# An audio tower on one core: stores of 127 rows in two transfers, the last group in pairs of samples

### What does this kernel compute?

```python
h = _L0_tok_ref(x, ..., 4, 2)                       # (64, 127, 192)
h = h + _L0_attn_ref(_layernorm(h, axis=-1), ...)
h = h + _L0_ffn_ref(_layernorm(h, axis=-1), ...)
# in the last: y = sum over experts e of cw[t, e] * w2[e] @ (silu(w1[e] x) * (w3[e] x)), plus the shared expert
return h                                            # (64, 127, 192), f32
```

### What does the change do?

The 127 rows of each store are cut into rows 0 to 111 and rows 112 to 126, one transfer each, both issued by SyncE one after the other. Groups 0 to 14 are stored as before four samples at a time. Group 15 is stored in two parts of two samples; a new semaphore, `last_acc`, is raised by VectorE after the second and after the fourth accumulation of the very last expert, in place of `acc_done`. So there are 34 transfers instead of 16.

```diff
-            for g in range(NG):
+            def store(first, count):
+
+                for rows in (slice(0, 112), slice(112, P)):
+                    sp.dma_start(out[first:first + count, rows, :].rearrange("b p d -> p b d"),
+                                 res[rows, first:first + count, :]).then_inc(s["stored"], 16)
+
+            for g in range(NG - 1):
 
                 sp.wait_ge(s["acc_done"], E * (g + 1) + NG)
-                sp.dma_start(out[TB * g:TB * g + TB, :, :].rearrange("b p d -> p b d"),
-                             res[:, TB * g:TB * g + TB, :]).then_inc(s["stored"], 16)
+                store(TB * g, TB)
                 copy_last_block(NG + 3 + g)
-            sp.wait_ge(s["stored"], 16 * NG)
+            for half_ in range(2):
+                sp.wait_ge(s["last_acc"], half_ + 1)
+                store(B - TB + 2 * half_, 2)
+            sp.wait_ge(s["stored"], 2 * 16 * (NG + 1))
...
                     ins = dve.scalar_tensor_tensor(r, y, weight, r, ALU.mult, ALU.add)
-                ins.then_inc(s["acc_done"], 1)
+                    if n == NE * NG - 1 and b % 2:
+                        ins.then_inc(s["last_acc"], 1)
+                if n < NE * NG - 1:
+                    ins.then_inc(s["acc_done"], 1)
```

More of the change, by code:

```diff
@@ L254, in audio_tower @@
             "gate_tanh", "gate_step", "ranks_started", "h1_psum", "h3_psum", "silu_done", "inner_done",
-            "inner_hi_done", "inner_lo_done", "y_psum", "acc_done", "stored",
+            "inner_hi_done", "inner_lo_done", "y_psum", "acc_done", "last_acc", "stored",
         )}
```

### What did one profiled run look like?

The page is one execution under the profiler, slowest core; times in us unless marked ns, Lnnn a source line. Parts: engine busy times, 40 slices in busy tenths (PEclk is TensorE's granted clock), DMA queues, the critical chain, the costliest instruction groups (busy, mean ns, idle before and its releaser), DMA issues.

```text
span 1075.8 us, 27231 instructions
## 1 busy us (share of the span) xinstructions
PE 988.9 (92%) x8608; PEld 685.3 (64%) x8608; DVE 801.8 (75%) x2549; ACT 695.8 (65%) x1722; POOL 570.4 (53%) x964
## 2 busy tenths in 40 slices
PE   2569999999999999999998899999999999999991
PEld 2457677787787777778765445556555565565651
DVE  5457888888888888888887399777677777776772
ACT  0157888889888889989998544444444444544441
POOL 2375666777776676776753434434444344443440
PEclk9999999999999999999999799999999999999996
DMA  7244555555555555555533010000000000000000
GB/s 246 82 112 128 136 152 142 156 146 151 156 146 148 150 146 151 152 149 150 144 90 88 15 21 14 7 21 21 22 20 18 18 18 20 20 20 21 20 18 18
DMA packets 87277, 92.84 MB, mean 86 GB/s; under 512 B 32640, under 2 KB 78304, under 8 KB 86880
## 3 DMA queue, kind: packets, MB, share of 16 engines
q1 hardware_dynamic: 87136, 91.10, 31.7%
HBM read 43.79 MB, written 6.24 MB: 47 GB/s over the span
## 4 chain that ended last, share of the span: by engine, by line
PE 75%; DVE 8%; DMA 4%; SPq 4%; issue 3%; ACT 3%; POOL 0%; ACTq 0%; DVEq 0%; POOLq 0%
PE tok_b L1113 15%; PE s_bank L1113 12%; PE pool_b L1113 9%; PE max_b L1113 8%; PE lat_b_ L1113 7%; PE q_bank L1113 6%; PE ctx_b L1260 5%; PE ctx_b L1113 4%; PE turn_b L1113 4%; DMA q_b<-max_hlT 3%; SPq L307 2%; PE pool_b L1158 2%; DVE res L981 2%; PE turn_b L1271 2%; SPq L315 1%
## 5 line engine op out<-in xcount | busy, mean ns | idle before, releaser
L479 POOL TENSOR_TENSOR q_b<-q_b,q_a 128x254 f16<-128x254 f32 x288 | 186.4, 668 | 259.2 <-ACT q_a L670 258.6
L670 ACT ACTIVATE q_a<-q_b 128x254 f16<-128x254 f32 x288 | 115.7, 415 | 111.0 <-DVE q_b L969 111.0
L898 DVE TENSOR_REDUCE row_max<-max_b 127x4 f32<-127x508 f32 x192 | 130.5, 680 | 58.3 <-PE max_b L1113 57.9
L1113 PE MATMUL tok_b<-w_tok_s,xT 96*128 96x192 f32 (+1 forms) x512 | 123.8, 370 | 29.4 <-DMA xT<-in_x_t 25.8
L618 ACT ACTIVATE stage<-s_bank,exp_scale 127x508 f32<-127x508 f32 x192 | 129.6, 675 | 7.3 <-PE s_bank L1113 6.0
L969 DVE SCALAR_TENSOR_TENSOR q_b<-lat_b_,inner_scale,q_a 128x254 f32<-128x254 f32 x144 | 62.7, 477 | 89.5 <-ACT q_a L659 89.2
L659 ACT ACTIVATE q_a<-tok_b,power 128x508 f32<-128x508 f32 x72 | 49.2, 683 | 107.0 <-PE tok_b L1113 107.0
L1113 PEld LDWEIGHTS tok_b<-w_tok_s,xT 96*128 96x128 f32 (+1 forms) x512 | 89.5, 208 | 43.3 <-issue 23.1
L387 POOL TENSOR_TENSOR wins<-wins,win_e 127x768 f32<-127x768 f32 x64 | 93.8, 1465 | 11.7 <-ACT win_e L533 11.7
L1113 PE MATMUL s_bank<-q_a,lat_a 128*127 128x508 f16 x192 | 78.3, 408 | 11.9 <-DMA q_b<-max_hlT 5.8
L891 DVE TENSOR_TENSOR q_lows<-q_bank,q_pair 128x254 f16<-128x254 f32 x192 | 79.9, 416 | 11.5 <-ACT q_pair L598 8.8
(11 more groups left out here) (185 smaller groups left out, 3049.1 us busy)
## 6 DMA issues: line engine op xcount, KB each, us to landing
wins<-in_x SPq DMA_DIRECT2D x64, 384.0 KB, 3.5
q_a<-q_pair SPq DMA_DIRECT2D x256, 95.2 KB, 2.2
xT<-in_x_t SPq DMA_DIRECT2D x64, 192.0 KB, 3.0
q_b<-q_lows SPq DMA_DIRECT2D x128, 95.2 KB, 2.2
out<-res SPq DMA_DIRECT2D x16, 381.0 KB
z2T<-in_w SPq DMA_DIRECT2D x2, 1728.0 KB, 8.9
q_pair<-z2T SPq DMA_DIRECT2D x32, 63.5 KB, 2.3
score<-score SPq DMA_DIRECT2D x64, 1.0 KB
```

The lines of the kernel that those rows point to most:

```text
L479: pool.tensor_tensor(inner_lo[:, half_, part], inner[:, half_, part], inner_hi[:, half_, part], ALU.subtract).then_inc(s["inner_lo_done"], 1)
L670: act.activation(inner_hi[:, half_, part], inner[:, half_, part], ACT.Copy).then_inc(s["inner_hi_done"], 1)
L898: dve.tensor_reduce(row_max[:, n % 2, :].rearrange("p (a q) -> p q a", a=2)[:, 2 * u:2 * u + 2, :], max_bank[0:P, 0:UW].rearrange("p (q a ...
L1113: return pe.matmul(out_, lhsT, rhs, start=start, stop=stop)
```

### How fast was the old version?

| what | value |
| --- | --- |
| time, median of 3 runs | 1077.6 us (1076.0 to 1078.02) |
| time of the profiled execution | 1077.6 us |
| its span | 1075.8 us |
| TensorE busy | 988.9 us (92%) |
| VectorE busy | 801.8 us (75%) |
| ScalarE busy | 695.8 us (65%) |
| GpSimd busy | 570.4 us (53%) |
| hardware DMA queue, share of 16 engines | 31.7% |
| stores of `res` | 16 of 381.0 KB |

### Did it help?

The kernel now needs 1.6% less time.

| what | before | after |
| --- | --- | --- |
| time, median of 6 runs | 1077.15 us (1073.76 to 1078.5) | 1058.78 us (1055.99 to 1062.34) |
| profiled execution: time, span | 1077.6, 1075.8 us | 1056.18, 1054.4 us |
| TensorE busy | 988.9 us | 985.4 us |
| VectorE busy | 801.8 us | 801.5 us |
| stores of `res` | 16 of 381.0 KB | 15 of 336.0 and 15 of 45.0, 2 of 168.0 and 2 of 22.5 KB |

The kernel before has three more runs here than in the table ahead of the change. The ratio is 0.9839 (95% interval 0.9817 to 0.9861). Of 1077.15 us that is 17.3 us less, between 15.0 and 19.7; the two medians by themselves differ by 18.4.

A forecast was written before the change was run, and what follows sets the result against it. The prediction took the last store, on one DMA engine, to bound the kernel's end. Last accumulation 1056.3, last issue near 1056.6, 2.3 to 3 us landing and 0.7 end: span 1060; with 1.8 on top, stated as 1061.5 us, range 1059.3 to 1064.0.

The forecast's parts named there:

- one engine carries a transfer of 127 rows: Tail after the last store's issue: one DMA engine carries 390 KB at 23 GB/s, 17 us of the 19.5 us.
- the 15 rows cost at most 1 us: Last store's remaining 15 rows, 22 KB: 1.0 us on one engine at 23 GB/s, less if they spread.
- each added issue takes 0.23 us: SyncE's store issues: 0.23 us each; the second pair's two follow 1056.3, so the last begins near 1056.6.
- from the last issue it takes 2.3 to 3 us to land and 0.7 to end: End of the kernel, after the last store issue near 1056.6: 2.3 to 3 us landing, some 0.7 us of end.
- the fifteen earlier stores gain nothing: Stage before the tail: these stores get shorter, but TensorE does not seem to wait for copies queued behind them; no gain.
- the time would be 1061.5 us: Whole kernel: span 1060, 16 us less, with the time 1.8 us above the span; faster given 0.95.
- the last accumulation's end at 1056.3: Start of the tail: the last two accumulations run together from 1055.57 to 1056.30 us, the base of the forecast sum.
- The way to end slower: Tail shrinks under 1 us with each transfer on one engine; fifteen added issues, 3.5 us, delay TensorE: about 1080; slower 0.02.

### Why was the prediction right in its mechanism and where its sizes were off?

The main cause: before, the last store, 390 KB in 127 rows, was carried by one of 16 DMA engines at 23 GB/s, and the kernel waited for it. With 112 rows in one transfer and 15 in another, the engines share it, and the time from the end of VectorE's last accumulation to the end of the span (the tail) fell from 19.5 to 3.2 us. That accounts for 16.3 of the 17.3 us measured (interval 15.0 to 19.7). With this split of the rows alone the tail was 3.5 us. With the last four samples stored in two pairs, but all 127 rows in each transfer, it was 18.6. So the row split brings 16.0 us and the pairs, on top of it, 0.3. These 0.3 us are read from one execution of each kernel; the times, 1058.78 and 1058.31 us, are too coarse to show them.

Point by point:

- That one engine carries a transfer of 127 rows, because a prime number can't be dealt out evenly. Shown for 127; no other prime was run. The share of the 16 engines was 0.07 in the tail; with the pairs alone, two transfers of 127 rows in flight still moved 23 GB/s at 0.07. When the rows were split the share reached 0.96 and the rate 267 GB/s. The Trainium skill, page "DMA: Bandwidth & Descriptors", section "Why a DMA increments its semaphore by 16 and not by 1", states that a DMA uses the largest number of engines up to 16 that divides the slowest dimension (larger than 1) of both its source and its destination, which makes 1 for 127 partitions; worked out from it, 112 rows go over 16 and 15 rows over 15. The traces agree on the 127 rows, and on the spread of the others, without counting their engines. With stores cut into 64 and 63 rows the tail was 3.9 us, where 63 rows on one engine would have made it 9 to 10; so it is not needed that 16 divides the rows. At the end of that store the share stood near 0.6, about nine engines' part.
- That the 15 rows cost at most 1 us. They cost less: they were spread. In the kernel with the row split alone all 390 KB of the last four samples were out in about 2 us, which one engine with its part of the 112 rows and all of the 15 could not do (2.9 us at 23 GB/s).
- That each added issue takes 0.23 us. Mis-sized: 0.32 to 0.51 us, 0.42 in the median. The last issue began 0.7 us after the last accumulation and not 0.3: 0.25 us went by until the first pair's second issue was over, and the second pair's first issue took 0.38.
- That from the last issue it takes 2.3 to 3 us to land and 0.7 to end. Mis-sized the other way: 2.0 to land and 0.5 to end, 2.5 in all. Together with the issues that makes a tail of 3.2 us where 3.7 was forecast. The two errors go opposite ways, so it is in part luck that the tail came out within 0.5 us.
- That the fifteen earlier stores gain nothing. Shown. From the first store to the last accumulation it is 366.02 us before, 366.03 after, and 366.02 with only the store of the last four samples changed. The copies issued behind the stores take 2.6 us to land now and 19.1 before, yet TensorE is busy throughout with either, so it did not wait for the blocks that they bring.
- That the time would be 1061.5 us. The terms of the forecast, a span of 1060 and 1.8 us on top, add up to 1061.8; the 1061.5 is 0.3 us short of its own sum. The median is 1058.78, half a microsecond below the stated range of 1059.3 to 1064.0; the ratio applied to the 1077.6 us from which the forecast started gives 1060.3, inside it. The step that was too coarse is the start of the sum: it took the last accumulation's end at 1056.3 from one profiled execution. That end stands at 1051 to 1056 us, from one execution to another, since the pipeline that goes before the first store ends at 685.0 to 690.4 us. It was late before the change and with the row split alone (690.3 and 690.4), early after the whole change, with the pairs alone and with only the last store changed (685.2, 685.0 and 685.3). Two stretches make the 5.1 us between before and after. By the last copy of the scores (issued at 538.6 and 535.4 us) 3.2 are there already. The rest comes after it. From 590 to 605 us, in that part, TensorE's mean granted clock was 0.66 in the two late executions and 0.84 to 0.92 in the three early ones (with 64 and 63 rows, whose first store began at 686.5, it was 0.72). All of this lies ahead of the changed instructions, and each kernel was traced once; why it differs, and whether the clock is the cause of the second part, stays open. The 1 us by which the measured gain exceeds the tail's may be the same scatter; it lies inside the interval.

The way to end slower that the prediction named, all transfers still on one engine and a time of about 1080 us, did not occur: transfers of 112, 15, 64 and 63 rows were all spread.

### What carries over to other kernels?

Before a store that the kernel's end waits for, look at the share of the DMA engines: a steady 0.06 or 0.07 is one engine of 16. If the outer count of the transfer is a prime such as 127, cutting off a part so that the rest divides by 16 is worth nearly all that there is (here 16.0 of 16.3 us for one transfer of 390 KB). It need not divide by 16: cut into 64 and 63 rows, the tail was 0.7 us longer than with 112 and 15, and 0.6 of that was longer issues. The same cut in the middle of this kernel, under a busy TensorE, was worth nothing, as nothing waited for those transfers. Halving the last transfer so that it starts earlier comes second: it brought 0.3 us once the rows were split.

### What did the runs show of the hardware?

- A transfer on one engine held back SyncE's next issue, not only the next transfer. Behind a store of 127 rows the issue of a copy of 64 rows took 14.5 to 14.7 us, and mostly 0.71 to 0.74 (1.5 once) behind stores cut into 112 and 15 rows; a second transfer of 127 rows right behind a first of 190.5 KB took 5.7 us to issue. The held issue ended before the 17 us of the store's data were over. It cost nothing here, as the stage was as long with it as without; a kernel with urgent issues behind such a store would have to be measured.
- The length of an issue does not follow the bytes: 0.23 us for 127 rows of 3 KB, 0.32 to 0.38 us for 112 rows of two samples, 0.47 for the 15 rows behind them, 0.60 and 0.51 for 64 and 63 rows of two samples. The reason was not sought.
- One engine alone moved 23 to 24 GB/s of 768-byte pieces; sixteen together about 250 at a share of 1.00 with the cut at 112 rows, under 16 GB/s each. So sixteen engines moved this store's bytes about eleven times as fast, not sixteen.
